# First chunk turned in the last attention steps, last batch finished beside the first expert products

**Trace summary.** How to read it: one execution, slowest core, us unless ns; L and a number is a source line. 1 busy time by engine, 2 the same in 40 slices (tenths; PEclk the granted TensorE clock), 3 DMA queues, 4 the chain that set the end, 5 groups by cost and what they waited for, 6 DMA issues and landing times.

```text
span 758.3 us, 14800 instructions
## 1 busy us (share of the span) xinstructions
PE 679.2 (90%) x5653; PEld 408.5 (54%) x5653; DVE 553.6 (73%) x1170; ACT 447.2 (59%) x810; POOL 284.1 (37%) x234
## 2 busy tenths in 40 slices
PE   3877877777878859999999999999999999999998
PEld 2643333323333325766766676666665565666665
DVE  5579889989899747544599469946963986748654
ACT  2117799899786858755765676576463524434332
POOL 3000135445330015544487438644741533122111
PEclk9999999999899988999999999999999999999999
DMA  4722343343321022001000100010000000000000
GB/s 143 223 62 61 105 122 116 94 129 108 102 63 45 21 108 67 1 2 50 1 1 2 49 1 1 1 50 1 1 1 1 1 1 29 1 29 1 29 1 29
DMA packets 38926, 35.12 MB, mean 46 GB/s; under 512 B 6180, under 2 KB 34376, under 8 KB 38728
## 3 DMA queue, kind: packets, MB, share of 16 engines
q1 hardware_dynamic: 38856, 34.17, 14.9%
HBM read 25.49 MB, written 8.68 MB: 45 GB/s over the span
## 4 chain that ended last, share of the span: by engine, by line
PE 57%; DVE 3%; ACT 1%; issue 1%; POOL 0%; DVEq 0%; ACTq 0%; POOLq 0%
PE ps_h L1182 17%; PE ps_o L1201 17%; PE ps_h L1233 6%; PE ps_o L1262 4%; PE ps_o L1291 3%; PE ps_turn L1233 2%; PE ps_turn L1276 2%; PE ps_side L1216 1%; PE ps_turn L1283 1%; PE ps_turn L1145 1%; PE ps_o L1197 1%; POOL rstd L1942 0%; DVE w L1721 0%; DVE w L1737 0%; PE ps_side L1158 0%
## 5 line engine op out<-in xcount | busy, mean ns | idle before, releaser
L685 DVE TENSOR_REDUCE neg_max<-scores 128x2 f32<-128x512 f32 x256 | 161.8, 681 | 24.3 <-PE scores L352 23.6
L1882 POOL TENSOR_TENSOR hidden<-act_h,hidden 128x512 f16<-128x512 f32 (+1 forms) x100 | 120.3, 1203 | 119.6 <-ACT hidden L1422 119.3
L562 ACT ACTIVATE probs<-scores_t 128x512 f32<-128x512 f32 x256 | 139.3, 601 | 36.5 <-PE scores_t L368 33.6
L1201 PE MATMUL ps_o<-w,hidden 128*128 128x256 f16 x1056 | 131.6, 273 | 0.0
L1182 PE MATMUL ps_h<-x_t,w 128*128 128x512 f16 x528 | 128.3, 379 | 0.0
L1615 DVE TENSOR_TENSOR act_h<-act_h,gates 128x512 f32<-128x512 f32 x88 | 71.5, 813 | 67.6 <-ACT act_h L1411 64.8
L1201 PEld LDWEIGHTS ps_o<-w,hidden 128*128 128x128 f16 x1056 | 103.2, 98 | 24.9
L1411 ACT ACTIVATE act_h<-ps_h,b 128x512 f32<-128x512 f32 x88 | 60.8, 691 | 85.7 <-PE ps_h L1182 85.0
L400 PE MATMUL sums<-probs,v_wide 128*32 128x256 f32 x1024 | 82.6, 409 | 9.5 <-ACT probs L562 9.3
L352 PE MATMUL scores<-stack 25*128 25x256 f16 x512 | 55.7, 298 | 32.0 <-DVE neg_max L685 26.4
L1888 POOL TENSOR_TENSOR hidden<-act_h,hidden 128x512 f16<-128x512 f32 x32 | 39.8, 1243 | 115.4 <-ACT hidden L1443 115.4
(11 more groups left out here) (211 smaller groups left out, 1108.1 us busy)
## 6 DMA issues: line engine op xcount, KB each, us to landing
parts_room<-part SPq DMA_DIRECT2D x48, 128.0 KB, 2.0
stack<-parts_room SPq DMA_DIRECT2D x64, 96.0 KB
stage<-in_L_ffn_routed_w_dram SPq DMA_DIRECT2D x8, 704.0 KB, 4.3
x<-in_x_dram SPq DMA_DIRECT2D x4, 512.0 KB, 8.2
context<-in_ctx_dram SPq DMA_DIRECT2D x4, 512.0 KB, 7.0
summary<-summary_room SPq DMA_DIRECT2D x1, 2048.0 KB, 7.5
out_dram<-x SPq DMA_DIRECT2D x8, 256.0 KB, 2.2
stage<-in_L_ffn_gate_w_dram SPq DMA_DIRECT2D x4, 256.0 KB, 3.2
```

Source lines behind the costliest of these rows:

```text
L562: act.activation(probs[:, (4 * n + g) % 3, r], scores_t[:, (16 * n + u) % 3, :].rearrange("p (s t) -> p s t", s=ST), ACT.Exp, scale=HD ** ...
L685: dve.tensor_reduce(neg_max[:, n % 2, at:at + ST], scores[:, score_bank(n, u), :].rearrange("p (s t) -> p s t", s=ST), AX.X, ALU.max, nega ...
L1201: mm = pe.matmul(ps_o[:, q // 2, q % 2, :], hidden[0:rows, n % BUFS, a, q * P:(q + 1) * P], rhs, start=(i == 0 and k == 0 and q % 2 == 0), ...
L1882: pool.tensor_tensor(hidden[0:rows, n % BUFS, 1], act_h[0:rows, n % BUFS], hidden[0:rows, n % BUFS, 0], ALU.subtract).then_inc(s["h_low"], 1)
```

**Starting point.**

| what | value |
|---|---|
| median of 3 runs (lowest to highest) | 760.47 us (759.42 to 764.4) |
| profiled execution: own time, span | 760.08 us, 758.3 us |
| PE, DVE, ACT, POOL busy, share of the span | 90%, 73%, 59%, 37% |
| share of the chain of waits: PE | 57% |
| PE busy, 270 to 275, 275 to 280, 280 to 285 us | 3.21, 0.44, 2.32 us of 5 |
| granted TensorE clock in these stretches | 1.00, 0.71, 0.50 |
| PE busy and clock, 285 to 290, 290 to 295, 295 to 300 us | 4.70, 5.00, 5.00 us; 0.50, 0.92, 1.00 |

**Task.**

```python
x = x + xattn(layernorm(x), ctx, mask, mask, Wq, bq, Wk, bk, Wv, bv)     # 16 heads, softmax
x = x + moe(layernorm(x))        # 2 shared and 16 routed experts, top 4 by a sigmoid router
x = x + mixing(layernorm(x), ctx, decay, W_in, b_in, W_out, b_out, gamma, beta)
x = x + mlp(layernorm(x))        # gate, up, down, and a table of 512 rows by top 8 of product keys
```

**Patch.** The first chunk's rows are normalised by VectorE and turned by TensorE in attention steps 14 and 15 and are cut into `x_t` there. `x_t` now lies over memory that the front phase has finished with, and `ps_turn` lives through both phases. The last batch leaves attention in the second phase: its sums are copied by ScalarE at the start, turned ahead of the first `up`, divided by VectorE behind the gate stages, turned back in slot 3 and added in slot 4. The gates of the first chunk are turned in slot 1 instead of -1. The additions to `x` of the first chunk (`grow`) stand in slots 1 to 4 instead of ahead of slot -4, and the wait for the mixing rows (`rows_in`) moves from before the slots to the second chunk.

```diff
 # front_phase
+        first_turns = {(LAST - 1, 7): 0, (LAST, 0): 1, (LAST, 1): 2, (LAST, 2): 3}
-        moments_at[LAST, 6], moments_at[LAST + 1, 2] = [LAST - 1], [LAST]
+        moments_at[LAST, 6] = [LAST - 1]
 # tensor
+            def first_turn(k):
+                if k == 0:
+                    pe.wait_ge(s["max_cut"], 2 * NB)
+                if k == 3:
+                    pe.wait_ge(s["first_low"], 1)
+                pe.wait_ge(s["first_rows"], k + 1)
+                for c in range(C):
+                    mm = pe.transpose(scores[:, k % 3, c * P:(c + 1) * P], first_rows[:, k, c::C], t["ident"][:])
+                mm.then_inc(s["first_turned"], 1)
-                        if on(k - 1):
+                        if 0 <= k - 1 < LAST:
                             turn_back(k - 1)
-                    if j == 6 and on(k):
+                    if j == 6 and 0 <= k < LAST:
                         turn_sums(k)
 # vector (scalar: sums_out likewise for k < LAST)
+            def first_rows_out(b):
+                dve.tensor_scalar(first_rows[:, b, :], t["x"][:, b, :], t["rstd"][:, b:b + 1], first_shift[:, b:b + 1],
+                                  ALU.mult, ALU.add).then_inc(s["first_rows"], 1)
+            def first_cut(b):
+                dve.wait_ge(s["first_turned"], b + 1)
+                dve.tensor_copy(x_t[:, 0, :, b * P:(b + 1) * P], turned).then_inc(s["first_high"], 1)
+                dve.tensor_tensor(x_t[:, 1, :, b * P:(b + 1) * P], turned, x_t[:, 0, :, b * P:(b + 1) * P], ALU.subtract).then_inc(s["first_low"], 1)
+                if (k, j) == (LAST - 1, TILES):
+                    for b in range(TILES):
+                        first_rows_out(b)
+                if k == LAST and j < TILES:
+                    first_cut(j)
 # mlp_phase, tensor
-            for k in range(TILES):
-                turn(k)
             router(0)
             for n, j, i in slots():
                 if n + AHEAD <= LAST:
                     up(n + AHEAD)
-                if i == -1:
+                if n == -AHEAD:
+                    turn_last_sums()
+                if n == 1:
                     gates_turn(0)
+                if n == 3:
+                    turn_last_back()
                 if i >= 0:
                     side(j, i)
                 if n >= 0:
                     down(n)
 # scalar
-            for k in range(TILES):
-                normalise(k, k)
-            for k in range(TILES):
-                high(k, k)
+            act.activation(last_sums, ps_turn[:, 1].rearrange("p (g t) -> p g t", g=2), ACT.Copy).then_inc(s["last_sums"], 1)
             sigmoid(0)
-            for b in range(TILES):
-                grow(b)
             for n, j, i in slots():
                 if n + AHEAD <= LAST:
                     relu_of(n + AHEAD)
-                if i == -1:
+                if n == 1:
                     gates_out(0)
-                if 0 <= n + AHEAD - 1 <= LAST:
+                    hidden_high(AHEAD - 1)
+                if 0 <= n + AHEAD - 1 <= LAST and n != 0:
                     hidden_high(n + AHEAD - 1)
-                if i == -1:
+                if n == 1:
                     gates_high(0)
 # scalar, side: the cut of weights in slots (0, 4, 5, 6, 11, 17) stays as it was
+                    if j == 0 and 0 < i <= TILES:
+                        grow(i - 1)
 # vector
-            for k in range(TILES):
-                low(k, k)
+            take_base(TILES, MIDDLE)
+            take_growth(0, TILES)
             dve.tensor_tensor(bias, bias, w["bs2"][:, 1], ALU.add).then_inc(s["bias"], 1)
             for k in range(6):
                 gate_stage(0, k)
-            dve.wait_ge(s["rows_in"], 48)
+            dve.wait_ge(s["rstd"], 1)
+            take_growth(TILES, MIDDLE)
+            norm_last()
             for n, j, i in slots():
+                if i == 0 and j == 1:
+                    dve.wait_ge(s["rows_in"], 48)
                 if n + AHEAD <= LAST:
                     gate(n + AHEAD)
                 if i == 0 and j == 0:
                     gates_low(0)
+                if n == 4:
+                    add_last()
+                if n == 8:
+                    dve.wait_ge(s["rstd"], 2)
+                    take_growth(MIDDLE, NB)
```

More of the change, by code:

```diff
@@ L124, in front_phase @@
         penalty = sb("penalty", [NB, D], F16)
-        mask_cols = sb("mask_cols", [P, ST, NB])
+        mask_cols = t["mask_cols"]
         stats = sb("stats", [P, NB, 6])
@@ L137, in front_phase @@
         total = sb("total", [1, 1])
-        rows = sb("rows", [P, TABLE_K + 1, D])
-        proj_rows = sb("proj_rows", [P, 2, C, D])
-        proj_cols = sb("proj_cols", [P, 2, C, D])
+        words, at = t["x_words"], (TABLE_K + 1) * D
+        rows = words[:, 0:at].rearrange("p (k d) -> p k d", k=TABLE_K + 1)
+        proj_rows, proj_cols = (words[:, at + i * 2 * C * D:at + (i + 1) * 2 * C * D].rearrange("p (a c d) -> p a c d", a=2, c=C) for i in range(2))
+        x_t = split_rows(t)
         biases = sb("biases", [1, 2, D])
@@ L158, in front_phase @@
         stage = sb("stage", [P, 2, STAGE])
+        first_rows = stage[:, 0, 0:TILES * D].rearrange("p (k d) -> p k d", k=TILES)
+        first_base = sb("first_base", [P, TILES])
+        first_shift = sb("first_shift", [P, TILES])
         scores = ps("scores", [P, 3, 2 * D])
         scores_t = ps("scores_t", [P, 3, 2 * D])
-        sums = ps("sums", [P, 2, D])
-        shared = ps("ps_shared", [P, 2, D])
+        shared, sums = (t["ps_turn"][:, i].rearrange("p (g t) -> p g t", g=2) for i in range(2))
         for n in ["w_in", "x_in0", "x_in1", "x_in2", "x_in3", "ctx_in0", "ctx_in1", "ctx_in2", "ctx_in3", "mask_in", "bias_in", "bv_in",
@@ L170, in front_phase @@
                   "v_mm", "v_done", "prob_mm", "exp", "av_done", "sums_evac", "turned", "inverse", "normed", "backed", "x1", "new_stats", "kept",
+                  "first_base", "first_rstd", "first_shift", "first_rows", "first_turned", "first_high", "first_low",
                   "piece_in0", "piece_in1", "piece_scaled", "piece_high", "piece_low"]:
@@ L179, in front_phase @@
             small_moves.append((w["bs1"][0:m, k:k + 1], bs1[k * P:k * P + m].rearrange("(p o) -> p o", o=1)))
-        flat = shared[:].rearrange("p a t -> p (a t)")
-        all_sums = sums[:].rearrange("p g t -> p (g t)")
+        flat, all_sums = (t["ps_turn"][:, i] for i in range(2))
         mean_slots = {(-3, 2): range(0, 6), (-2, 0): [6], (-2, 1): [7], (-2, 3): [8], (-2, 4): [9], (-2, 5): [10],
@@ L438, in turn_sums @@
                 pe.wait_ge(s["sums_evac"], n + 1)
[L439 to L442, removed]
+                pe.wait_ge(s["v_done"], n + 2)
                 for tt in range(ST):
@@ L462, in context_means @@
                         mm.then_inc(s["mean_mm"], 1)
+            def first_turn(k):
[7 more added lines that the diff above has]
+                mm.then_inc(s["first_turned"], 1)
             def late(k, j):
+                if (k, j) in first_turns:
+                    first_turn(first_turns[k, j])
                 context_means(mean_slots.get((k, j), []))
@@ L604, in step @@
                     b, i = turned_pair(k, j)
-                    if j == SUMS_SLOT and on(k):
+                    if j == SUMS_SLOT and 0 <= k < LAST:
                         sums_out(k)
@@ L738, in new_moments @@
                 dve.bn_aggr(t["moments"][:, n, :], new_stats[:, n % 2]).then_inc(s["kept"], 1)
-            def late(k, j):
+            def first_rows_out(b):
+                if b == 0:
+                    dve.wait_ge(s["first_shift"], 1)
+                    dve.wait_ge(s["piece_low"], cuts_before(PIECES))
+                dve.tensor_scalar(first_rows[:, b, :], t["x"][:, b, :], t["rstd"][:, b:b + 1], first_shift[:, b:b + 1],
+                                  ALU.mult, ALU.add).then_inc(s["first_rows"], 1)
+            def first_cut(b):
+                turned = scores[:, b % 3, 0:C * P].rearrange("p (c n) -> p c n", c=C)
+                dve.wait_ge(s["first_turned"], b + 1)
+                dve.tensor_copy(x_t[:, 0, :, b * P:(b + 1) * P], turned).then_inc(s["first_high"], 1)
+                dve.wait_ge(s["first_high"], b + 1)
+                dve.tensor_tensor(x_t[:, 1, :, b * P:(b + 1) * P], turned, x_t[:, 0, :, b * P:(b + 1) * P], ALU.subtract).then_inc(s["first_low"], 1)
+            def late(k, j):
+                if (k, j) == (LAST - 1, TILES - 1):
+                    dve.wait_ge(s["kept"], TILES)
+                    dve.tensor_scalar(first_base[:], t["moments"][:, 0:TILES, 1], EPS, None, ALU.add).then_inc(s["first_base"], 1)
+                if (k, j) == (LAST - 1, TILES):
+                    dve.wait_ge(s["first_rstd"], 1)
+                    dve.scalar_tensor_tensor(out=first_shift[:], in0=t["moments"][:, 0:TILES, 0], scalar=-1.0, in1=t["rstd"][:, 0:TILES],
+                                             op0=ALU.mult, op1=ALU.mult).then_inc(s["first_shift"], 1)
```

(120 more changed lines are left out.)

**Estimate beforehand.** It took one serial path through the phase boundary, then back-to-back TensorE work, to bound the kernel: 10.3 + 2.4 - 0.6 - 4.5 = 7.6 us gained, so 753.0 us, range 748.5 to 757.5.

**After the run.** The edit saved 0.65% of the run time.

The changed kernel takes 756.23 us (median of 18 runs, 753.34 to 761.16), against 761.3 us for the kernel before on the same chips (18 runs, 758.96 to 765.39). The ratio is 0.9935, 95% interval 0.9916 to 0.9954: some 5 us less, 0.65%.

A forecast was written before the change was run, and what follows sets the result against it.

The forecast's parts named there:

- Routing starts 10.3 us earlier, 0.4 us of slower attention included: At the phase boundary: with only the values ahead of the barrier, routing starts at about 275.0 instead of 285.30 us.
- the allowance of 0.4 us: In the last attention steps: the first chunk's four turns and cuts, beside exponents that keep ScalarE full, cost 0.4 us.
- 2.4 us more if the clock holds: First four products behind the barrier: 4 x 1.30 us at full clock instead of 7.55 us at half clock, 2.4 us gained.
- worst case: Behind the barrier: hole grows to some 12 us, TensorE's clock halves, first products pay 2.4 us again; kernel takes 762 us.
- 0.6 us for the last batch's transposes in the stream: In TensorE's stream behind the barrier: the last batch's six transposes come in and cost 0.6 us.
- A hole of 4.5 us, from weights landing 11.6 us after the phase's first issue: TensorE wants its turn at 287.8 us; ScalarE's weight wait, cut, relu, gates and normalisation last until about 292.3: 4.5 us lost.

**Why the prediction was right in its direction and too high in its size.**

The forecast was 753.0 us, 7.5 us less than before. Measured were 756.2 us, 5 us less, inside the range of 748.5 to 757.5.

The main cause of the gain, shown: the last batch's exit from attention left the path to the first expert products. With that exit alone put back ahead of the barrier, and the first chunk still turned early, the kernel took 761.4 us, ratio 0.9986 to the kernel before: all the gain was gone. Its trace differs where it should: routing starts 6.79 us after the start of attention's last value products instead of 2.86, and the stretch behind it, from routing to the first bias products, is the same (28.79 and 28.86 us). So the rest of the change, the early turn included, gains nothing measurable without that move. The trace says where its share went: routing starts 6.4 us sooner after the last values than in the kernel before (6.79 us instead of 13.22), and this gives back 1.4 us of slower attention, a hole of 3.1 us and 1.9 us for a fall of the clock behind the hole. Whether moving the last batch alone, with the chunk turned behind the barrier, would gain the same was not tried.

Point by point:

- *Routing starts 10.3 us earlier, 0.4 us of slower attention included.* It was 10.36 us earlier counted from the last values, but attention slowed by 1.40 us: 8.96 us in all. The step that failed is the allowance of 0.4 us. Four pairs of transposes stand in slots that were set by ScalarE's exponents; each pair took 0.5 us of TensorE, and ScalarE stood idle 0.68, 0.61, 0.25 and 0.25 us ahead of its next exponents, where it had been idle 0.41 us in all. TensorE had been busy 4.6 of 5 us in this stretch of the kernel before: there was no room of 0.5 us in a slot of 1.08 us. Also, the first DMA of the new phase was issued 1.63 us after the last work, and not 1.25.
- *2.4 us more if the clock holds.* It held at the first products, which took 5.18 us for four instead of 7.55. But it fell to half behind the hole (0.50 from 298 to 302 us): one turn, one down and one up product took 0.70, 2.56 and 2.26 us instead of 0.23, 1.31 and 1.29, 2.7 us lost. The step that failed is that a term of +2.4 us was counted for the clock and none against it for the hole of the next term; the prediction had a fall in the hole only in its worst case. In all five traces, the kernel before included, TensorE ran at half clock at least once in this stretch.
- *0.6 us for the last batch's transposes in the stream.* 0.43 and 0.22 us: as said.
- *A hole of 4.5 us, from weights landing 11.6 us after the phase's first issue.* It was 3.90 us, at the turn that was named: the weights landed 11.82 us after the first issue, the cut and what follows it took 5.67 us more, and TensorE wanted its turn after 13.59 us. But the weights are not all of it. With the weights issued ahead of the mixing rows the hole was 1.33 us there and 0.98 us one turn later; with the cut moved to later slots it was 1.33 us. So some 1.6 to 2.6 us of the 3.9 were the wait for the weights and the cut; the rest, 1.33 us in both kernels, remains on the way through relu, gates and VectorE's gating, which ScalarE also passes ahead of that normalisation.

The sum by the traces: 10.36 - 1.40 + 2.37 - 0.65 - 3.90 - 2.69 = 4.1 us, beside 5 us in the medians. Both lie in the interval of the measured ratio, 3.5 to 6.4 us. The profiled execution itself shows only 0.6 us of gain, as it had lost 3.56 us by batch 13, ahead of the changed stretch; most of that belongs to this one execution, as three kernels with the same attention lost 0.3 to 1.25 us there.

What stays open is when the clock falls. With a pause of 1.8 us at the barrier it held at the first product in the changed kernel, and fell at the first product in two kernels with the same pause: the one with the weights first, and the one with the cut moved, whose instructions are the same up to there. In the Trainium skill, the page "TensorE: Matmul & The Clock Gate", section "Part 1: The HAM clock gate (the "warmup" mystery)", says that the monitor runs free of the kernel and that the point of transition varies between runs. These three traces agree with that, but one trace of each does not show how often.

**What to carry to other kernels.**

Where a serial exit of the last tile stands between two phases, look for room for that exit beside the next phase's first products: here it was worth 5 us on top of an earlier preparation of the next phase, which without it gained nothing measurable. When a start moves earlier, look up every transfer that the following slots wait for: its landing moves with the barrier, but its user can move further. Where a sum counts a gain for TensorE's clock and leaves a hole behind it, count the loss behind the hole too: here it was 2.7 us against 2.4 us.

**What the runs showed of the hardware that was not expected.**

VectorE's gating (two inputs from SBUF) slows down beside GpSimd. Timeline of the changed kernel, VectorE's and then GpSimd's rows:

```profile
297.18 1.65 DVE L1698 TENSOR_TENSOR act_h<-act_h,gates 128x512 f32<-128x512 f32 x1
...
303.63 0.69 DVE L1698 TENSOR_TENSOR act_h<-act_h,gates 128x512 f32<-128x512 f32 x1 [2.02 <-ACT act_h L1496]
```

```profile
295.50 2.78 POOL L1997 TENSOR_TENSOR hidden<-act_h,hidden 128x512 f16<-128x512 f32 x2 [6.75 <-ACT hidden L1507]
```

The same operation took 1.65 us when it started inside GpSimd's two subtractions, which ended at 298.28 us, and ended 0.55 us after them; with GpSimd idle it took 0.69 us. In the Trainium skill, the page "SBUF — State Buffer", section "SBUF: two separate sides", says that a VectorE instruction with two SBUF inputs and a GpSimd instruction that reads SBUF hold a shared port in turn, for the whole instruction; these rows agree. With the weights first in the queue, the chain of waits ahead of the second hole of 0.98 us leads through the same operation: two gatings took 1.65 and 1.61 us, beside GpSimd, with a weight cut of 1.31 us between them. That these 1.9 us more than twice 0.69 us opened the hole is likely, and no run shows it by taking them out.
